# Five of the first group's experts moved ahead of the pooled routing in a one-core vision tower

## The chip, the core and the metric

The kernel runs on one core of one Trainium2 chip. The time is the device time of one execution in microseconds (us). TensorE (PE in the rows) multiplies matrices into PSUM, with weight loads as rows of their own (PEld); VectorE (DVE), ScalarE (ACT) and GpSimd (POOL) do the elementwise work; SyncE (SP) issues DMAs. Each engine runs its instructions in the order in which the program puts them and waits on semaphores where it needs another engine's result.

## The reference, cut to what matters

Sixty-four images become 64 tokens of 64 numbers each, and four layers follow, each an attention-like mixer and a mixture of experts. The change concerns the first layer's experts and a step of the third layer's.

```python
# layer 0 (called n = 0 in the kernel): one routing per IMAGE, from the mean token
logits = jnp.mean(x, axis=1) @ Wr + br
routing_weights = jax.nn.softmax(logits, axis=-1)
expected_loads = routing_weights.sum(axis=0) * (N / B)
scale = jnp.where(expected_loads > capacity, capacity / expected_loads, 1.0)
routing_weights = jax.nn.softmax(routing_weights * scale, axis=-1)
top_w, top_i = jax.lax.top_k(rw_tok, K);  top_w = jax.nn.softmax(top_w, axis=-1)
h = jax.nn.gelu(jnp.einsum('nd,edf->enf', xf, W1) + b1[:, None, :], approximate=False)
y = jnp.einsum('enf,efd->end', h, W2) + b2[:, None, :]
out = jnp.einsum('ne,end->nd', w_dense, y).reshape(B, S, D)
out = _layer_norm(out + x, gamma, beta)
# layer 2: per expert gain ln_g and shift ln_b before the first matrix
xe = xn[None, :, :] * ln_g[:, None, :] + ln_b[:, None, :]
h = jax.nn.gelu(jnp.einsum('end,edh->enh', xe, W1) + b1[:, None, :], approximate=False)
```

All eight experts are computed for every token; the routing only sets the weights with which their outputs are summed. So an expert's output doesn't depend on the routing, and its weight does.

## The kernel before

The tokens lie in four groups g = 0 to 3 of 1024 tokens. The program has three stages. The **front** makes the tokens from the images and runs the first attention, one quarter of the images at a time; its last steps for the last quarter (`attend`, q = 3) are a sum of products, a transpose back, a normalisation (`ln1`) and the transposes that give XM, the tokens with features on partitions, from which the image means are taken. The **pooled routing** (`pooled_pe`, `pooled_act`, `pooled_dve`) is a chain of tiny steps that passes from TensorE to VectorE to ScalarE and back: logits of the means, two softmaxes, the top two experts, a tanh in place of the two-way softmax, and a matmul with a matrix of ones (into bank IB) that spreads each image's weights over the partitions, from where two copies take them to IMGS. Beside it stands the **setup**: 16 matmuls of one column (`setup_pe`) that fold layer 2's shift into the bias `b1_2`, seven small VectorE products for layer 2's mixer, and eight GpSimd products that fold layer 2's gain into `w1_2`.

The **blocks** stage is the rest. A block is one layer's experts for one group, (n, g); it is cut into steps. For layer 0 a step is one expert: `expert_up` (two products, four passes on TensorE), `expert_act` (two Gelus on ScalarE from PSUM), `expert_down` (two products, four passes), `expert_scale` (VectorE: output plus bias, times weight, from PSUM) and `expert_add` (GpSimd adds it into YE; the last expert of a block is added by VectorE in `experts_end`). A function `plan` lays everything out beforehand on a common row of slots, one expert step in a slot: a block's steps run as soon as its tokens are there, a `finish` thread (transpose YE back, residual, normalisations) begins when a block's steps are over, and a mixer thread when its group's finish has come far enough. Banks 5, 6 and 7 of PSUM (RING) serve these threads; banks 0 to 2 hold the up products, 3 and 4 the down products. Each engine's program is written out slot by slot, so the plan fixes every engine's order.

Slots 0 to 31 hold layer 0's 32 steps. After them a block's steps wait for routing, and slots become longer. From slot 73 to slot 200 of the plan a step stands in every slot.

## Time and profile before

| | us |
|---|---|
| median of three runs | 857.08 |
| lowest and highest run | 845.92, 860.18 |
| profiled execution | 855.97 |
| its span, first to last instruction | 854.2 |
| TensorE busy in the span | 698.2 (82%) |
| VectorE, ScalarE, GpSimd busy | 492.8, 441.9, 338.5 |

The span is the profiled execution less 1.8 us around it. Times inside it are counted from its start. The granted clock of TensorE (PEclk) is written as a share of full speed: 1.00 is 2.4 GHz, 0.50 is 1.2 GHz, and over the span its mean is 0.89.

### The profile page before, as it was taken

How to read it: one execution, taken by the hardware profiler on the slowest of the kernel's cores; microseconds unless marked ns; L12 is line 12 of the kernel's file. 1: busy time of each engine (PE TensorE's matmuls, PEld its weight loads, DVE VectorE, ACT ScalarE, POOL GpSimd, SP SyncE). 2: the span in 40 equal slices, each digit the busy share in tenths (PEclk: the TensorE clock that was granted, in tenths of full speed). 3: DMA queues.
4: the chain of work that ended last, by engine and by line, in shares of the span. 5: the costliest groups of instructions: out<-in, count | busy, mean ns of one | idle time of the engine just before them, and what ended most of it. 6: DMA issues, size and time to landing. Idle time of an engine off the chain costs nothing. (4 is left out here: it accounts for less than half of the span.)

```text
span 854.2 us, 13410 instructions
## 1 busy us (share of the span) xinstructions
PE 698.2 (82%) x5068; PEld 281.4 (33%) x5068; DVE 492.8 (58%) x817; ACT 441.9 (52%) x629; POOL 338.5 (40%) x301
## 2 busy tenths in 40 slices
PE   2737976875999975677758999999999999998993
PEld 0204532334223333354344323333333333322220
DVE  0326888845377989756756355242433645566464
ACT  0104768952557643543424555656566565564562
POOL 1004568722666543413261333212123253453664
PEclk9678999985899966879677999999999999998997
DMA  9991125010000031330403012111211232332542
GB/s 230 251 207 31 36 56 168 2 51 26 0 1 1 1 84 30 89 85 17 101 1 78 25 51 52 50 46 29 51 28 51 64 88 74 78 99 77 146 121 54
DMA packets 29696, 58.30 MB, mean 68 GB/s; under 512 B 16896, under 2 KB 17984, under 8 KB 28480
## 3 DMA queue, kind: packets, MB, share of 16 engines
q1 hardware_dynamic: 28768, 56.75, 25.8%
q8 instruction: 41, 0.67, 0.3%
q10 hardware_dynamic: 864, 0.69, 0.3%
q14 instruction: 23, 0.19, 0.1%
HBM read 53.75 MB, written 2.62 MB: 66 GB/s over the span
## 5 line engine op out<-in xcount | busy, mean ns | idle before, releaser
L1048 ACT ACTIVATE BIG<-PS,p_b 128x512 f32<-128x512 f32 x352 | 223.1, 685 | 130.4 <-PE PS L1023 130.0
L1095 POOL TENSOR_TENSOR YE<-YE,BIG 128x512 f32<-128x512 f32 x124 | 163.0, 1315 | 244.3 <-DVE BIG L1081 210.3
L1023 PE MATMUL PS<-XM,p_w 64*128 64x512 f32 x704 | 214.4, 659 | 2.5 <-ACT BIG L1048 2.5
L1035 PE MATMUL PS<-BIG,p_w 128*64 128x512 f32 (+1 forms) x768 | 194.8, 634 | 9.1 <-DVE BIG L1081 5.6
L1081 DVE SCALAR_TENSOR_TENSOR BIG<-PS,p_b2T,BIG 128x512 f32<-128x512 f32 x116 | 85.8, 747 | 147.3 <-PE PS L1035 135.2
L1023 PEld LDWEIGHTS PS<-XM,p_w 64*128 64x128 f32 x704 | 61.1, 192 | 101.1 <-ACT BIG L1048 58.0
L1035 PEld LDWEIGHTS PS<-BIG,p_w 128*64 128x64 f32 (+1 forms) x768 | 35.7, 136 | 143.8 <-issue 85.6
L773 POOL TENSOR_TENSOR BIG<-p_w,WORK 128x768 f32<-128x768 f32 (+2 forms) x22 | 36.9, 1693 | 19.8 <-ACT p_w L710 10.8
L344 POOL TENSOR_SCALAR LNS<-LNS 128x8 f32<-128x8 f32 x16 | 3.2, 198 | 104.6 <-DVE LNS L340 104.1
L799 ACT ACTIVATE XT<-XT 128x2048 f32<-128x2048 f32 (+1 forms) x22 | 38.2, 1752 | 8.5 <-DVE XT L773 6.5
L799 ACT ACTIVATE BIG<-BIG 128x2048 f32<-128x2048 f32 (+1 forms) x22 | 38.2, 1752 | 7.3 <-DVE BIG L773 4.2
L344 POOL TENSOR_SCALAR SMALL<-SMALL 128x8 f32<-128x8 f32 x20 | 5.1, 256 | 88.5 <-DVE SMALL L340 87.5
L345 POOL TENSOR_TENSOR SMALL<-SMALL,HALFPOW 128x8 f32<-128x8 f32 x20 | 33.1, 1657 | 1.7
L813 PE MATMUL PS<-XT,p_w 128*32 128x128 f32 (+3 forms) x256 | 24.6, 488 | 10.0 <-ACT XT L799 9.9
L813 PE MATMUL PS<-BIG,p_w 128*32 128x128 f32 (+3 forms) x256 | 23.7, 473 | 10.9 <-ACT BIG L799 10.8
L614 PE MATMUL PS<-BIG,p_rowmap 112*32 112x448 f32 x128 | 19.2, 735 | 15.4 <-DMA BIG<-in_x 15.4
L773 POOL TENSOR_TENSOR XT<-p_w,WORK 128x768 f32<-128x768 f32 (+2 forms) x18 | 29.9, 1669 | 3.9 <-PE PS L813 3.9
L773 DVE TENSOR_TENSOR XT<-p_w,PS 128x1024 f32<-128x1024 f32 (+4 forms) x22 | 29.4, 1356 | 2.5 <-PE PS L813 2.4
L1076 DVE SCALAR_TENSOR_TENSOR BIG<-PS,p_b2T,IMGS 128x512 f32<-128x512 f32 x28 | 20.9, 746 | 15.0 <-PE PS L1035 10.3
L1115 PE MATMUL PS<-p_I,YE 128*128 128x128 f32 x64 | 12.8, 333 | 19.4 <-DVE YE L1105 19.3
L345 POOL TENSOR_TENSOR LNS<-LNS,HALFPOW 128x8 f32<-128x8 f32 x16 | 26.7, 1670 | 1.3
L773 DVE TENSOR_TENSOR BIG<-p_w,PS 128x1024 f32<-128x1024 f32 (+3 forms) x22 | 25.7, 1186 | 0.3 <-PE PS L813 0.2
(268 smaller groups left out, 1005.6 us busy)
## 6 DMA issues: line engine op xcount, KB each, us to landing
BIG<-w_scratch SPq DMA_DIRECT2D x128, 256.0 KB, 3.9
BIG<-in_x SPq DMA_DIRECT2D x8, 1568.0 KB, 17.6
p_w<-in_w SPq DMA_DIRECT2D x2, 1024.0 KB, 4.8
p_w<-in_w SPq DMA_DIRECT2D x3, 512.0 KB, 3.5
h_scratch<-XA SPq DMA_DIRECT2D x32, 32.0 KB, 6.5
LNB<-XA SPq DMA_DIRECT2D x32, 32.0 KB, 2.0
H<-h_scratch SPq DMA_DIRECT2D x8, 128.0 KB, 3.0
out<-H SPq DMA_DIRECT2D x8, 128.0 KB, 2.7
```

Of the source, the lines that this page charges most:

```text
L345: nc.gpsimd.tensor_tensor(stat(st, 3, g), stat(st, 3, g), HALFPOW[:, 0:8], ALU.pow).then_inc(S["rstd"], 1)
L614: ins = nc.tensor.matmul(PS[32 * g:32 * g + 32, b, 0:448], w["rowmap"][:, c, :], IMG[0:112, u % 3, 2 * g:2 * g + 2, c, :], start=c == 0, s ...
L773: return tensor_tensor(gate_view(x)[:, first:first + n], u, c, ALU.add)
L799: nc.scalar.activation(GATE[x % 4][:, 0:n], GATE[x % 4][:, 0:n], ACT.Sigmoid).then_inc(s_gate, 1)
L813: ins = nc.tensor.matmul(PS[32 * g:32 * g + 32, q % 2, 0:8 * ni].rearrange("p (t i) -> p t i", t=8), w["w0"][:, k, :], gate[:, p - first + ...
L1023: nc.tensor.matmul(PS[:, ZBANKS[h % 3], :], w[f"w1_{n}"][r, c * P:(c + 1) * P], XM[r, g * 512:(g + 1) * 512], start=True, stop=True).then_ ...
L1035: ins = nc.tensor.matmul(PS[64 * b:64 * b + 64, YBANKS[o % 2], :], w[f"w2_{n}"][r, c, :], HB[r, k % 2, b * 512:(b + 1) * 512], start=start ...
L1048: nc.scalar.activation(HB[:, k % 2, b * 512:(b + 1) * 512], PS[:, ZBANKS[h % 3], :], GELU[n], bias=w[f"b1_{n}"][:, c:c + 1]).then_inc(s_ha ...
L1076: ins = nc.vector.scalar_tensor_tensor(out=by_image(term), in0=by_image(y), scalar=b2, in1=IMGS[:, e, g, :].unsqueeze(2).broadcast_to([P, ...
L1081: ins = nc.vector.scalar_tensor_tensor(out=term, in0=y, scalar=b2, in1=WB[:, u, 512 * (o % 2):512 * (o % 2) + 512], op0=ALU.add, op1=ALU.mult)
L1095: nc.gpsimd.tensor_tensor(YE[:, m % 2, :], YE[:, m % 2, :], TERM[:, o % 2, :], ALU.add).then_inc(s_termed, 1)
L1115: ins = nc.tensor.transpose(PS[:, b, i * P:(i + 1) * P], YE[:, m % 2, i * P:(i + 1) * P], w["I"][:, :])
```

## The change

Five of block (0, 0)'s eight steps get slots before the blocks stage: three in the last slots of the front (beside the last quarter's normalisation), two inside the pooled routing. Their outputs, and those of the three steps after them, can't be weighted yet. So ScalarE writes output plus bias to SBUF (`early_keep`, tile KEPT), and when IMGS is there VectorE multiplies (`early_scale`), GpSimd adds (`early_add`) and VectorE ends the sum (`early_end`). The finish of block (0, 0) begins at slot 3 in place of 7, and later slots of the plan come five earlier (the last step stands in slot 195 in place of 200). The setup's products leave the pooled routing: they become a thread that starts at slot 33, with TensorE, VectorE and GpSimd in slots 33, 34 and 35. A Gelu of one column (LOADED) ahead of the early steps brings the Gelu table in.

```diff
+        EARLY, AHEAD, EARLY_END, SETUP_FROM = 8, 5, 3, 33
-            at, banks, begin, steps = {}, {}, {}, []
+            at, banks, begin, steps = {}, {}, {}, [c - AHEAD for c in range(EARLY)]
+                if t == EARLY_END:
+                    going.append(["finish", *BLOCKS[0], 0])
+                if t == SETUP_FROM:
+                    going.append(["setup", 0, 0, 0])
+        KEPT = BIG[:, 8832:8832 + 512 * EARLY].rearrange("p (e n) -> p e n", e=EARLY)
         def pooled_pe(pe):
-            pe.wait_ge(s_late, 16 * n_late)
             pe.wait_ge(s_mean, NQ)
...
             ins.then_inc(s_logits, 1)
+            expert_up(pe, AHEAD - 2)
+            expert_down(pe, AHEAD - 3)
             pe.wait_ge(s_probs, 1)
...
-            setup_pe(pe)
+            expert_up(pe, AHEAD - 1)
+            expert_down(pe, AHEAD - 2)
             pe.wait_ge(s_imgw, 1)
...
         def pooled_act(s):
...
+            expert_act(s, AHEAD - 2)
+            early_keep(s, AHEAD - 3)
             s.wait_ge(s_gap, 1)
             nc.scalar.activation(RV[0:64, 5, 0:1], RV[0:64, 3, 0:1], ACT.Tanh, scale=0.5).then_inc(s_tanh, 1)
+            expert_act(s, AHEAD - 1)
+            early_keep(s, AHEAD - 2)
+        def early_keep(s, k):
+            s.wait_ge(s_down, k + 1)
+            nc.scalar.activation(KEPT[:, k, :], PS[:, YBANKS[k % 2], :], ACT.Identity, bias=w["b2T_0"][:, k:k + 1]).then_inc(s_kept, 1)
+        def early_scale(v, o):
+            by_image = lambda x: x.rearrange("p (i t) -> p i t", t=NT)
+            v.wait_ge(s_kept, o + 1)
+            v.wait_ge(s_imgs, 2)
+            nc.vector.tensor_tensor(by_image(YE[:, 0, :] if o == 0 else KEPT[:, o, :]), by_image(KEPT[:, o, :]),
+                                    IMGS[:, o, 0, :].unsqueeze(2).broadcast_to([P, 8, NT]), ALU.mult).then_inc(s_eterm, 1)
+        def early_add(p, o):
...
+            nc.gpsimd.tensor_tensor(YE[:, 0, :], YE[:, 0, :], KEPT[:, o, :], ALU.add).then_inc(s_eadd, 1)
+        def early_end(v):
...
+            nc.vector.tensor_tensor(YE[:, 0, :], YE[:, 0, :], KEPT[:, EARLY - 1, :], ALU.add).then_inc(s_yevac, 1)
         def front_pe(pe):
...
+                if t in EARLY_AT:
...
+                    expert_up(pe, EARLY_AT[t])
+                    if EARLY_AT[t] > 0:
+                        expert_down(pe, EARLY_AT[t] - 1)
         def front_act(s):
...
+                if t == EARLY_FROM - 1:
+                    nc.scalar.activation(LOADED[:, :], w["b3"][:, :], ACT.Gelu)
+                if t in EARLY_AT:
...
+                    expert_act(s, EARLY_AT[t])
+                    if EARLY_AT[t] > 0:
+                        early_keep(s, EARLY_AT[t] - 1)
```

The places below show how each engine's order moves. On TensorE, from the end of the last quarter's attention to the spreading of the image weights, before:

```order
L847 MATMUL PS<-p_I,p_w_3 128x64 x8
L854 MATMUL PS<-p_I,XA 128x128 x4
L399 MATMUL PS<-p_rw,SMALL 32x8 x2
L402 MATMUL PS<-BIG,p_ones 64x8
L456 MATMUL PS<-p_lnb,p_w_2 128x1 x16
L460 MATMUL PS<-p_wkT,p_wqT 64x64 x2
L405 MATMUL PS<-BIG,p_ones 128x512
```

And now the same stretch of TensorE (L872 is the old L854, the transposes that give XM; L411 the old L399, the logits; L416 the old L402, the loads; L420 the old L405; L1056 is `expert_up`, L1070 `expert_down`):

```order
L1070 MATMUL PS<-BIG,p_w_0 64x512 x2
L872 MATMUL PS<-p_I,XA 128x128 x4
L1056 MATMUL PS<-XM,p_w_0 128x512 x2
L1070 MATMUL PS<-BIG,p_w_0 64x512 x2
L411 MATMUL PS<-p_rw,SMALL 32x8 x2
L1056 MATMUL PS<-XM,p_w_0 128x512 x2
L1070 MATMUL PS<-BIG,p_w_0 64x512 x2
L416 MATMUL PS<-BIG,p_ones 64x8
L1056 MATMUL PS<-XM,p_w_0 128x512 x2
L1070 MATMUL PS<-BIG,p_w_0 64x512 x2
L420 MATMUL PS<-BIG,p_ones 128x512
```

Between each two steps of the chain there now stands an expert's up product and the down product of the one before it, and the 16 one-column products are gone. On ScalarE, from the last quarter's squares to the copy of the image weights, before:

```order
L336 ACTIVATE LNB<-XA 128x512
L881 COPY XM<-PS 128x512
L411 ACT_TABLE_LOAD
L411 ACTIVATE BIG<-BIG 64x8 x2
L413 ACTIVATE RV<-RV 64x1
L465 ACTIVATE AW<-PS 128x64
L467 COPY IMGS<-PS 64x256
```

And now on ScalarE (L1083 is the Gelu, L1089 `early_keep`, L899 the copy to XM, L429 the two exponentials, L433 the tanh):

```order
L1083 ACTIVATE BIG<-PS,p_b_0 128x512 x4
L1089 ACTIVATE BIG<-PS,p_b2T 128x512
L1083 ACTIVATE BIG<-PS,p_b_0 128x512 x2
L1089 ACTIVATE BIG<-PS,p_b2T 128x512
L899 COPY XM<-PS 128x512
L429 ACT_TABLE_LOAD
L429 ACTIVATE BIG<-BIG 64x8 x2
L1083 ACT_TABLE_LOAD
L1083 ACTIVATE BIG<-PS,p_b_0 128x512 x2
L1089 ACTIVATE BIG<-PS,p_b2T 128x512
L433 ACTIVATE RV<-RV 64x1
```

The copy to XM, on which the means and so the whole routing wait, now stands behind the third expert's Gelus and the second's `early_keep`, and a table load, two Gelus and a copy stand ahead of the tanh. The third place is VectorE where layer 1's block (1, 1) is routed (L1218 reads its logits, L371 and on find the top two), before:

```order
L329 SCALAR_TENSOR_TENSOR LNB<-SMALL,H 128x512
L1218 TENSOR_TENSOR BIG<-PS,p_rb 128x2x4x8
L371 TENSOR_REDUCE RV<-BIG 128x8
L372 TENSOR_TENSOR BIG<-BIG,RV 128x64
```

And now, with the setup's products in between (L340 is the old L329, L1276 the old L1218):

```order
L340 SCALAR_TENSOR_TENSOR LNB<-SMALL,H 128x512
L486 TENSOR_TENSOR p_b_2<-p_b_2,PS 128x16
L487 TENSOR_SCALAR MIXB<-p_mix 128x3
L491 TENSOR_SCALAR p_wkrv<-p_wkrv,p_mix 128x64
L491 TENSOR_SCALAR p_wkrv<-p_wkrv,MIXB 128x64
L491 TENSOR_SCALAR p_wkrv<-p_wkrv,p_mix 128x64
L491 TENSOR_SCALAR p_wkrv<-p_wkrv,MIXB 128x64
L491 TENSOR_SCALAR p_wkrv<-p_wkrv,p_mix 128x64
L491 TENSOR_SCALAR p_wkrv<-p_wkrv,MIXB 128x64
L1276 TENSOR_TENSOR BIG<-PS,p_rb 128x2x4x8
L382 TENSOR_REDUCE RV<-BIG 128x8
```

On GpSimd, at the same place, eight products of the setup (L499) now follow the adds of block (1, 0):

```order
L1153 TENSOR_TENSOR YE<-YE,BIG 128x512 x5
L499 TENSOR_SCALAR p_w_2<-p_w_2,p_lng 128x256 x8
L355 TENSOR_SCALAR SMALL<-SMALL 128x8
L356 TENSOR_TENSOR SMALL<-SMALL,HALFPOW 128x8
```

Before, these eight stood ahead of all of the blocks' work on GpSimd, and the row of five adds was followed at once by the two rows of the normalisation.

## Rows read from the trace of the kernel before

**Rows 1.** Stretches: length, busy PE, PEld, DVE, ACT, POOL (instructions), granted clock, DMA share, GB/s.
```profile
210.00:220.00 10.00, 10.00 (x24) 3.21 (x24) 2.52 (x10) 4.63 (x8) 7.54 (x8) 0.57 0.00 0
220.00:240.00 20.00, 20.00 (x82) 4.98 (x78) 9.22 (x13) 12.20 (x20) 9.97 (x8) 1.00 0.00 0
...
320.00:340.00 20.00, 10.96 (x88) 5.55 (x85) 19.18 (x39) 5.86 (x10) 7.59 (x6) 0.61 0.10 26
480.00:840.00 360.00, 350.96 (x1918) 115.57 (x1918) 180.88 (x304) 213.16 (x346) 134.99 (x120) 0.99 0.25 68
```
**Rows 2.** Timeline, end of the front: start, duration, engine, line, tiles [idle before, releaser].
```profile
198.05 1.12 PE L854 MATMUL PS<-p_I,XA 128*128 128x128 f32 x4 [6.35 <-DVE XA L364]
...
200.66 0.28 PE L399 MATMUL PS<-p_rw,SMALL 64*32 64x8 f32 x4 [1.49 <-DVE SMALL L912]
```
**Rows 3.** Timeline, the pooled routing.
```profile
202.57 0.38 PE L402 MATMUL PS<-BIG,p_ones 64*64 64x8 f32 x2 [1.64 <-DVE BIG L431]
...
202.88 6.98 PE L456 MATMUL PS<-p_lnb,p_w 64*128 64x1 f32 x32
...
204.25 0.21 ACT L411 ACTIVATE BIG<-BIG 64x8 f32<-64x8 f32 x1 [2.36 <-DVE BIG L427]
...
206.64 0.20 ACT L413 ACTIVATE RV<-RV 64x1 f32<-64x1 f32 x1 [2.19 <-DVE RV L378]
...
208.23 0.68 DVE L446 TENSOR_TENSOR BIG<-p_order,BIG 64x512 f32<-64x512 f32 x1
...
210.20 1.22 PE L405 MATMUL PS<-BIG,p_ones 64*128 64x512 f32 x1
```
**Rows 4.** Timeline, setup on VectorE and the first steps of the blocks.
```profile
212.65 0.15 DVE L474 TENSOR_SCALAR MIXB<-p_mix 128x3 f32<-128x3 f32 x1
212.70 1.28 ACT L1048 ACT_TABLE_LOAD   x1
...
213.81 0.24 DVE L478 TENSOR_SCALAR p_wkrv<-p_wkrv,MIXB 128x64 f32<-128x64 f32 x1
...
214.02 1.27 ACT L1048 ACTIVATE BIG<-PS,p_b 128x512 f32<-128x512 f32 x2
...
218.66 1.13 PE L1023 MATMUL PS<-XM,p_w 64*128 64x512 f32 x4
...
219.72 1.08 PE L1035 MATMUL PS<-BIG,p_w 128*64 128x512 f32 x4
...
235.21 0.66 PE L1115 MATMUL PS<-p_I,YE 128*128 128x128 f32 x4
```
**Rows 5.** Groups of instructions by line: count, busy us, mean ns; idle before.
```profile
L1048 ACT ACTIVATE BIG<-PS,p_b 128x512 f32<-128x512 f32 x352 | 223.1, 685 | 130.4 <-PE PS L1023 130.0
...
L1095 POOL TENSOR_TENSOR YE<-YE,BIG 128x512 f32<-128x512 f32 x124 | 163.0, 1315 | 244.3 <-DVE BIG L1081 210.3
...
L1170 POOL TENSOR_TENSOR H<-H,p_beta 128x512 f32<-128x512 f32 x8 | 11.6, 1445 | 0.0
...
L485 POOL TENSOR_SCALAR p_w<-p_w,p_lng 128x256 f32<-128x256 f32 x8 | 7.5, 943 | 13.6 <-DVE p_b L471 12.9
```
**Rows 6.** Timeline, the routing of block (1, 1).
```profile
322.40 1.06 PE L1199 MATMUL PS<-p_rw,XM 64*128 64x8 f32 x16
...
325.02 3.02 POOL L1095 TENSOR_TENSOR YE<-YE,BIG 128x512 f32<-128x512 f32 x2 [1.42 <-DVE BIG L1081]
...
326.83 0.22 DVE L1218 TENSOR_TENSOR BIG<-PS,p_rb 128x64 f32<-128x64 f32 x1
...
327.34 0.79 DVE L372 TENSOR_TENSOR BIG<-BIG,RV 128x64 f32<-128x64 f32 x1
...
333.97 0.20 POOL L344 TENSOR_SCALAR SMALL<-SMALL 128x8 f32<-128x8 f32 x1 [5.93 <-DVE SMALL L340]
```
**Rows 7.** Timeline, VectorE and GpSimd at the same time, in four places.
```profile
245.43 2.95 POOL L1095 TENSOR_TENSOR YE<-YE,BIG 128x512 f32<-128x512 f32 x2
245.59 1.66 DVE L364 TENSOR_TENSOR XA<-XA,SMALL 128x512 f32<-128x512 f32 x1 [0.66 <-POOL SMALL L345]
...
256.52 0.69 DVE L364 TENSOR_TENSOR XA<-LNB,SMALL 128x512 f32<-128x512 f32 x1 [0.62 <-POOL SMALL L345]
...
302.19 1.65 POOL L345 TENSOR_TENSOR SMALL<-SMALL,HALFPOW 128x8 f32<-128x8 f32 x1
...
302.59 0.22 DVE L375 TENSOR_TENSOR BIG<-RV,p_prio 128x64 f32<-128x64 f32 x1
```
**Rows 8.** Timeline, SyncE's queue: the last of the late parameters' loads is issued.
```profile
145.86 0.43 SPq L1003 DMA_DIRECT2D p_eh<-in_eh  x1
```

More of the change, by code:

```diff
@@ L203, in build @@
         BY_DVE = {o for terms in LAST_TERMS for o in terms}
-        POOL_ADDS = [sum(1 for o in range(x + 1) if OUTPUTS[o][2] > 0 and o not in BY_DVE) for x in range(len(OUTPUTS))]
+        LOADED = sb("LOADED", [P, 1])
+        KEPT = BIG[:, 8832:8832 + 512 * EARLY].rearrange("p (e n) -> p e n", e=EARLY)
+        POOL_ADDS = [sum(1 for o in range(x + 1) if o >= EARLY and OUTPUTS[o][2] > 0 and o not in BY_DVE) for x in range(len(OUTPUTS))]
         STEP_OF = {o: k for k, terms in enumerate(TERMS_AT) for o, e, r, start, stop in terms if stop}
@@ L227, in run, with threads @@
                         self.due = self.slots[offset]
-        def threads(eng, mixers, finish):
+        def threads(eng, mixers, finish, setup=None):
             drains = eng is not nc.tensor
             out = [Thread(("finish", n, g), finish(eng, m, n, g), drains) for m, (n, g) in enumerate(BLOCKS)]
+            if setup:
+                out.append(Thread(("setup", 0, 0), setup(eng), drains))
             for n, g in BLOCKS:
@@ L566, in front_plan @@
                     for _, name, count, until in [y for y in FRONT_CLAIMS[kind] if y[0] == o]:
-                        runs = [FRONT_RING[j:j + count] for j in range(len(FRONT_RING) - count + 1)]
+                        allowed = RING if (kind, i) == ("attend", NQ - 1) else FRONT_RING
+                        runs = [allowed[j:j + count] for j in range(len(allowed) - count + 1)]
                         runs = [r for r in runs if all(held[b] is None and b not in taken for b in r)]
@@ L592, in build @@
         BANKS.update(FRONT_BANKS)
+        BANKS["steps", 0, 0] = (2, 3, 4)
+        EARLY_FROM = FRONT_AT["attend", 0, NQ - 1][8]
+        EARLY_AT = {EARLY_FROM + k: k for k in range(AHEAD - 2)}
         s_img = [sem(f"images_loaded_{i}") for i in range(3)]
@@ L1685, in blocks_pe @@
         def blocks_pe(pe):
[L1686 removed]
+            running = threads(pe, (a1_pe, a2_pe, a3_pe), finish_pe, setup_pe)
             for t in range(SLOTS):
@@ L1718, in blocks_pool @@
                     thread.run(t)
-                if t - 2 in STEP_IN:
+                for o in range(max(1, 2 * t - 2), min(2 * t, EARLY - 1)):
+                    early_add(p, o)
+                if STEP_IN.get(t - 2, 0) >= EARLY:
                     expert_add(p, STEP_IN[t - 2])
```

101 lines of the change are left out of this document (60 added, 41 removed).

## The prediction

> **What bounds the kernel now.** I read the busy time by stretches first. From 480 to 840 us TensorE works 351 of 360 us at full clock [rows 1]: that half of the run is bound by TensorE's expert steps, its work is untouched, and it simply starts sooner or later. So the change is worth what it does to the time at which that stretch begins. Ahead of it I went through the timeline from 181 us. From 190 to 210 us TensorE waits for the last quarter's normalisation (6.35 us idle before the transposes at 198.05) and for the routing's small steps [rows 2, 3]. From 210 to 240 us it is full, at first at half clock (a granted 0.57 from 210 to 220, then 1.00) [rows 1]. From 320 to 340 us VectorE is busy 19.18 of 20 us and TensorE 10.96 [rows 1]: there VectorE's row of small routing steps sets the pace. The change takes work out of the TensorE-bound stretch, lengthens the chain of waits ahead of it, and puts the setup into the VectorE-bound one. These three are the sum.
>
> **The routing chain, step by step.** Its end is the spreading matmul, at 210.20 now [rows 3].
>
> First, the copy to XM stands behind the third expert's Gelus and the second's `early_keep`. These need, after the transposes, an up product and a down product on TensorE. At full clock these take 1.13 and 1.08 us [rows 4], the keep is a ScalarE pass of the Gelu's shape, 0.69 [rows 5], and the transposes gain 0.46 (1.12 at half clock, 0.66 at full [rows 2, 4]): +2.4, and some 0.4 for the hand-overs, +2.8. At half clock the products double, the transposes gain nothing and start 0.5 later, since the first down product is still running: +5.6. TensorE was at full clock only after long stretches of dense work in these rows; the early steps keep it nearly busy from 191 us, so I take +3.3, near the full-clock end. The logits move from 200.66 to 204.0.
>
> Second, an up and a down product stand between logits and loads: 0.28 + 2.21 at full clock against 1.91 now (200.66 to 202.57 [rows 2, 3]), +0.5; at half clock +2.8. I take +0.7.
>
> Third, on ScalarE a table load (1.28), two Gelus (1.27) and a keep (0.69) now come between the second exponential and the tanh [rows 4, 5], 3.3 us with hand-overs, in a gap that is 2.19 long now [rows 3]: +1.2.
>
> Fourth, the one-column products go. They end at 209.86, while the weights are ready at 208.91; with the small product behind them they held the spreading matmul until 210.20 [rows 3]: -1.3.
>
> Sum: +3.9, with ends +3.2 and +8.3. The spreading matmul starts at 214.1 (213.4 to 218.5).
>
> On the third step a page of the Trainium skill speaks against the change. The trace shows a table load of 1.28 us and the Gelu 1.32 us after its start [rows 4], so a switch costs 1.3. The Trainium skill (ScalarE: Activation LUTs, section What ACT_TABLE_LOAD costs, and the rule under Table sets to batch calls by set) gives 1283 ns and a drain of about 1380 ns for every switch. By it the third step would be an estimated 1.4 us longer; the 1.32 us in the row leave no room for the drain, so the row decides.
>
> **From the spreading matmul to the first group's transposes.** Now these are 25.0 us apart (210.20 to 235.21 [rows 3, 4]), in which TensorE does nine steps and a bit. Afterwards TensorE has six slots to fill. At full clock a step is 2.07 to 2.21 us [rows 4], so with the two small matmuls about 14; with the clock at half for the first 6 us, as it now is until past 218 us, about 17. But the finish waits for YE, and this sum runs on VectorE and GpSimd with a new shape: eight products of two SBUF tensors (0.69 each, from the undisturbed row of 256.52 [rows 7]), six GpSimd adds (1.32), the beta addition that GpSimd's order puts ahead of the last add (1.45) and a last VectorE add [rows 5]. A VectorE product with two SBUF tensors waits where a GpSimd add runs: 1.66 us beside adds, 0.69 alone [rows 7]. If they alternate, the sum is 5.5 + 7.9 + 1.4 + 0.7 = 15.5 us, from 2 to 3 us after the spreading matmul; if they overlap fully it is some 13. So the transposes start between 15 and 18.5 us after the matmul; I take 17.2, both limits together. That is 214.1 + 17.2 = 231.3 against 235.21, with one more step (2.07) already done: the stream of steps is 6.0 us ahead. Ends: 214 + 15 gives +8.3 to +9 us, 218.5 + 18.5 gives +0.3.
>
> Nothing between here and 300 us changes but the slot numbers: all is five slots earlier, and apart from two normalisation steps that swap with adds on GpSimd no engine has a new order, so I carry the 6.0 on.
>
> **The setup in its new place.** Before, its GpSimd and VectorE parts ran at 210 to 218 us while both engines had nothing else. At slot 34 VectorE is in the stretch that it bounds. Own work: from 212.65 to 213.81 + 0.24 seven products [rows 4], with the bias addition ahead of them 1.8 to 2 us, all on the path to block (1, 1)'s weights: +2. TensorE: the 16 products took 6.98 us at half clock [rows 3]; at full clock at least 3.5 by the ratio of the two clocks, an estimate. Now it has 3.4 us between the end of the logits (323.46) and the moment at which VectorE reads them (326.83 [rows 6]). That hides 3.5 and not 7.0: 0 to +2.7, and I take 0, since the steps just before run at full clock. GpSimd: eight products of 0.94 [rows 5], one behind the other, 8.2 us. They fit into the time until its next normalisation, since VectorE feeds that no sooner than 7.1 us after 326.83, plus 2 of delay [rows 6]. But they read SBUF beside VectorE's routing. L372 took 0.79 us under the end of an add (325.02 + 3.02 = 328.04) and ends with it [rows 6], while L375 was not held by a GpSimd power of 1.65 us on 8 columns (0.22 [rows 7]). Seven of the routing's operations read two SBUF tensors; if each waits for the product that is running, the chain is 5.2 us longer; if the products don't hold the port, 0. The product of 256 columns lies nearer to the add than to the power, but not each operation meets one, so I take +2.5. Setup in all: +4.5, ends +2 and +10.
>
> **The sum.** 855.97 - 6.0 + 4.5 = 854.5 us for the profiled execution. The median of the three runs is 1.1 above that execution, so the forecast for the median is **855 us**: the change gives back most of what it takes. A difference of 2%, 17 us, is about what a measurement of this kernel can tell from no change, and the three runs before are 14 us apart.
>
> **Rivals.**
>
> *The clock stays up and the port is free.* The early steps keep TensorE at full clock through the routing, +3.2 for the chain, 15 us to the transposes, +8.7 ahead; the setup costs its own 2. For it: only short gaps are left on TensorE from 191 to 205 us. Against: after the second early pair there is nothing for TensorE between the loads and the tanh's end. 857.1 - 8.7 + 2 = 850.
>
> *The setup's GpSimd products hold up the routing of block (1, 1).* This is the other side. The place is the 20 us in which VectorE is busy for 19.18 [rows 1]; the price is 2 + 5.2, and 2.7 more if the one-column products run at half clock as they do now. It decides from the point at which it is dearer than the 6.0 gained: the port alone gives 857.1 - 6.0 + 7.2 = 858, and with the half clock and a chain of +8.3 ahead 857.1 - 1.4 + 9.9 = 866. For it: L372 in its row [rows 6]. Against: L375. The Trainium skill (SBUF — State Buffer, section Who interferes with whom) says that a VectorE instruction with two SBUF inputs and a GpSimd instruction that reads SBUF exclude each other for the whole instruction. By this rule the 858 would come; the add's row agrees with it, and the power's row does not.
>
> *The early steps don't run early.* If up products had to wait for late weights or banks, the chain would be longer with nothing gained: 210.20 + 3.9 and the old 25 us, 861. Against it: the last late load is issued at 145.86 [rows 8], some 45 us before the first early step.
>
> **How the numbers follow.** Forecast (850 to 860 around 855) 0.48; clock and port favourable, 850 with 845 to 853, 0.27; the port at the setup, 858 to 866, 0.22; not early, 0.03. The range that leaves out about a tenth at each end is 845 to 865, which takes in both ends of the chain and the port's full price and the spread of runs. Faster by over 2% would need 840: all five steps' time (10.3 us), the whole half-clock loss of 210 to 218 us and no price at the setup, 0.04. Slower by over 2% would need 874, beyond the sum of all upper ends, 0.03. Within 2%: 0.93.
>
> **What the new profile would show.** The copy to XM behind a keep, about 3 us after it now starts; logits near 204 and the spreading matmul near 214; VectorE's products stretched to 1.3 us and more beside the adds; the first group's transposes near 231. Near 320 us the seven small products ahead of block (1, 1)'s logits and, if the port holds, routing operations of 0.8 to 1 us in place of 0.22 for 8 us. From there to the end all should be shifted by one constant. The prediction is wrong if TensorE's clock falls in other places than I count, or if block (1, 1)'s routing is not what the following stretch waits for, so that the setup costs nothing.

## The result and the profile after

| | before | changed |
|---|---|---|
| median, 20 runs each | 856.88 | 858.37 |
| lowest and highest | 843.21, 864.52 | 851.50, 865.78 |
| profiled execution, span | 855.97, 854.2 | 861.05, 859.3 |

The ratio is 1.0072 (95% interval 1.0045 to 1.0099): slower by less than the 2% that a measurement of this kernel tells, where I had forecast 1.5 us in the change's favour. The ratio leaves out slow executions, more than 1.5% above the fastest of their own kernel, which are 2 of the 20 of the changed kernel and, by its lowest time, 12 of the 20 of the kernel before, so it reads the change as dearer than the medians of all executions do. Those stand 1.5 us apart (ratio 1.0017), while either kernel's executions scatter over 14 to 21 us: no gain shows, and a loss isn't clear of the scatter in them either.

The timeline of the changed kernel, from the last quarter's transposes to the last ones ahead of block (1, 0)'s logits: start, duration, engine, line [idle before, releaser]. These rows answer to [rows 2 to 4].

```profile
199.14 1.12 PE L872 MATMUL PS<-p_I,XA 128*128 128x128 f32 x4
205.45 0.23 PE L411 MATMUL PS<-p_rw,SMALL 64*32 64x8 f32 x4 [2.18 <-DVE SMALL L930]
205.61 2.08 PE L1056 MATMUL PS<-XM,p_w 64*128 64x512 f32 x4
207.62 1.74 PE L1070 MATMUL PS<-BIG,p_w 128*64 128x512 f32 x4
209.29 0.28 PE L416 MATMUL PS<-BIG,p_ones 64*64 64x8 f32 x2
...
217.04 2.07 PE L420 MATMUL PS<-BIG,p_ones 64*128 64x512 f32 x2
...
233.72 0.66 PE L1173 MATMUL PS<-p_I,YE 128*128 128x128 f32 x4 [0.27 <-DVE YE L1107]
...
251.84 0.66 PE L1173 MATMUL PS<-p_I,YE 128*128 128x128 f32 x4 [2.41 <-DVE YE L1163]
...
286.03 1.07 PE L1344 MATMUL PS<-BIG,AW 64*64 64x512 f32 x4 [1.38 <-ACT BIG L1248]
...
294.90 0.66 PE L1243 MATMUL PS<-p_I,XA 128*128 128x128 f32 x4 [2.11 <-DVE XA L375]
```

The last three in the kernel before:

```profile
255.03 0.66 PE L1115 MATMUL PS<-p_I,YE 128*128 128x128 f32 x4
286.28 1.08 PE L1286 MATMUL PS<-BIG,AW 64*64 64x512 f32 x4 [0.33 <-ACT BIG L1190]
290.29 0.66 PE L1185 MATMUL PS<-p_I,XA 128*128 128x128 f32 x4
```

The first group's transposes start at 233.72 in place of 235.21, with one more step behind TensorE, so the lead is there. Then TensorE waits 2.41, 1.38 and 2.11 us at places where the kernel before waited 0, 0.33 and 0; with its other waits that is 7.5 us between these transposes and the logits of block (1, 0), against 4.0 before. The timeline of the changed kernel where block (1, 1) is routed, which answers to [rows 6]:

```profile
323.47 5.35 PE L479 MATMUL PS<-p_lnb,p_w 64*128 64x1 f32 x31
...
328.71 2.04 PE L1257 MATMUL PS<-p_rw,XM 64*128 64x8 f32 x15
329.07 0.17 DVE L486 TENSOR_TENSOR p_b<-p_b,PS 128x16 f32<-128x16 f32 x1 [1.09 <-PE PS L479]
329.34 3.08 POOL L499 TENSOR_SCALAR p_w<-p_w,p_lng 128x256 f32<-128x256 f32 x3 [0.24 <-DVE p_b L486]
330.89 0.23 DVE L1276 TENSOR_TENSOR BIG<-PS,p_rb 128x64 f32<-128x64 f32 x1 [0.34 <-PE PS L1257]
331.67 0.38 DVE L384 TENSOR_TENSOR BIG<-BIG,p_prio 128x64 f32<-128x64 f32 x1
332.60 0.47 DVE L387 SCALAR_TENSOR_TENSOR BIG<-BIG 128x64 f32<-128x64 f32 x1
333.70 0.39 DVE L391 TENSOR_TENSOR BIG<-BIG,p_prio 128x64 f32<-128x64 f32 x1
```

The 16 one-column products take 5.3 us ahead of the logits. VectorE, which in the kernel before was busy with other work up to its first routing operation, now waits 1.09 us for them, does its own eight operations of the setup (L486 to L491), and waits again for the logits (0.34). Beside GpSimd's products three routing operations take 0.38 to 0.47 us in place of 0.22; most are not touched.

**One set of marks for all runs.** Executions differ by some 10 us before the pooled routing begins: VectorE's last layer-norm scale of the front (L364 before, L375 after) starts between 190.7 and 203.0 us, whatever the kernel. So the marks below count from its start. Each is the start of a row: the loads' matmul, the spreading matmul, the first group's transposes, the route logits of blocks (1, 0) and (2, 0) on TensorE, the first routing operation of block (1, 1) on VectorE; the last is the end of the span. R is from the logits of (1, 0) to the routing of (1, 1).

| run | loads | spread | transp. | (1,0) | (1,1) | R | (2,0) | end | median | ratio (95%) |
|---|---|---|---|---|---|---|---|---|---|---|
| before | 5.26 | 12.89 | 37.90 | 99.75 | 129.52 | 29.77 | 251.02 | 656.89 | 856.88 | |
| e12 before again | 5.27 | 12.90 | 39.81 | 101.67 | 131.47 | 29.80 | 251.52 | 656.07 | 849.99 (one) | |
| changed | 11.91 | 19.66 | 36.34 | 100.18 | 133.51 | 33.33 | 255.62 | 661.92 | 858.37 | 1.0072 (1.0045 to 1.0099) |
| e8 changed again | 9.45 | 17.19 | 34.06 | 98.03 | 129.48 | 31.45 | 249.40 | 655.86 | 858.75 | 1.0053 (1.0016 to 1.0090) |
| e1 setup slot 34 | 9.49 | 17.23 | 34.08 | 97.98 | 126.73 | 28.75 | 249.40 | 655.76 | 856.49 | 1.0084 (1.0044 to 1.0124) |
| e2 products twice | 9.46 | 17.20 | 34.06 | 97.99 | 134.73 | 36.74 | 259.91 | 666.29 | 864.69 | 1.0192 (1.0133 to 1.0251) |
| e3 GpSimd late | 11.58 | 19.31 | 36.00 | 99.82 | 133.85 | 34.03 | 255.24 | 661.35 | 857.83 | 1.0077 (1.0042 to 1.0111) |
| e4 setup alone | 5.27 | 11.67 | 38.42 | 100.26 | 133.11 | 32.85 | 253.26 | 657.82 | 858.05 | 1.0102 (1.0067 to 1.0137) |
| e5 products slot 10 | 9.46 | 17.19 | 34.06 | 101.94 | 131.72 | 29.78 | 253.83 | 659.81 | 859.94 | 1.0055 (1.0013 to 1.0098) |
| e6 four early | 6.51 | 14.25 | 32.04 | 95.43 | 128.16 | 32.73 | 250.31 | 656.22 | 858.13 | 1.0014 (0.9961 to 1.0066) |
| e7 finish early | 9.51 | 17.23 | 33.88 | 98.90 | 131.74 | 32.84 | 253.38 | 659.28 | 854.82 | 0.9995 (0.9949 to 1.0040) |
| e9 early alone | 11.92 | 20.23 | 37.89 | 103.53 | 133.40 | 29.87 | 255.75 | 661.84 | 857.26 | 1.0044 (0.9999 to 1.0090) |
| e10 three early | 8.39 | 15.55 | 35.39 | 97.23 | 126.59 | 29.36 | 260.63 | 665.26 | 859.52 | 1.0064 (1.0026 to 1.0102) |
| e11 same, finish early | 8.21 | 15.00 | 35.24 | 104.04 | 133.48 | 29.44 | 265.94 | 669.15 | 868.50 | 1.0151 (1.0088 to 1.0214) |
| e13 e10, GpSimd later | 8.35 | 15.14 | 35.63 | 97.46 | 126.99 | 29.53 | 248.95 | 654.73 | 851.17 | 0.9956 (0.9924 to 0.9988) |
| e14 setup in front | 6.76 | 13.16 | 36.08 | 97.92 | 127.45 | 29.53 | 247.55 | 652.49 | 853.71 | 0.9975 (0.9937 to 1.0014) |

Five comparisons stand in it, each with its own runs of the kernel before: the first; e1 to e4 (median of before 852.40); e5 to e8 (857.84); e9 to e12 (857.89); e13 and e14 (857.14). In the one of e1 to e4 the kernel before ran lower than in all others, so its ratios read some 0.5% high, and I compare those four with each other.

### The profile page after: what moved, and what is told of

It reads as the page before. It is cut to its first block and busy times, and to the rows that moved or that the text cites. A ratio compares the mean times of both kernels' runs of the same rounds, so it can differ in the third digit from the quotient of the medians.

```text
span 859.3 us, 13424 instructions
## 1 busy us (share of the span) xinstructions
PE 711.6 (83%) x5068; PEld 285.5 (33%) x5068; DVE 494.2 (58%) x817; ACT 448.5 (52%) x639; POOL 341.1 (40%) x301
## 5 line engine op out<-in xcount | busy, mean ns | idle before, releaser
L1083 ACT ACTIVATE BIG<-PS,p_b 128x512 f32<-128x512 f32 x352 | 223.3, 686 | 131.4 <-PE PS L1056 131.0
L1153 POOL TENSOR_TENSOR YE<-YE,BIG 128x512 f32<-128x512 f32 x118 | 156.0, 1322 | 245.1 <-DVE BIG L1139 218.5
L1056 PE MATMUL PS<-XM,p_w 64*128 64x512 f32 x704 | 218.4, 671 | 4.1 <-ACT BIG L1083 4.1
L1070 PE MATMUL PS<-BIG,p_w 128*64 128x512 f32 (+1 forms) x768 | 197.5, 642 | 7.4 <-DVE BIG L1139 4.7
L1056 PEld LDWEIGHTS PS<-XM,p_w 64*128 64x128 f32 x704 | 61.5, 195 | 100.0 <-ACT BIG L1083 58.4
L1070 PEld LDWEIGHTS PS<-BIG,p_w 128*64 128x64 f32 (+1 forms) x768 | 36.1, 138 | 145.6 <-issue 93.6
L831 PE MATMUL PS<-XT,p_w 128*32 128x128 f32 (+3 forms) x256 | 24.5, 486 | 10.6 <-ACT XT L817 10.5
L347 ACT ACTIVATE BIG<-LNB 128x512 f32<-128x512 f32 x20 | 12.6, 630 | 23.5 <-DVE LNB L340 18.7
## 6 DMA issues: line engine op xcount, KB each, us to landing
BIG<-in_x SPq DMA_DIRECT2D x8, 1568.0 KB, 16.7
```

Of the source, the lines that this page charges most:

```text
L347: nc.scalar.activation(square, tiles(XC, g) if mid is None else mid, ACT.Square).then_inc(S["squared"], 1)
L831: ins = nc.tensor.matmul(PS[32 * g:32 * g + 32, q % 2, 0:8 * ni].rearrange("p (t i) -> p t i", t=8), w["w0"][:, k, :], gate[:, p - first + ...
L1056: nc.tensor.matmul(PS[:, ZBANKS[h % 3], :], w[f"w1_{n}"][r, c * P:(c + 1) * P], XM[r, g * 512:(g + 1) * 512], start=True, stop=True).then_ ...
L1070: ins = nc.tensor.matmul(PS[64 * b:64 * b + 64, YBANKS[o % 2], :], w[f"w2_{n}"][r, c, :], HB[r, k % 2, b * 512:(b + 1) * 512], start=start ...
L1083: nc.scalar.activation(HB[:, k % 2, b * 512:(b + 1) * 512], PS[:, ZBANKS[h % 3], :], GELU[n], bias=w[f"b1_{n}"][:, c:c + 1]).then_inc(s_ha ...
L1153: nc.gpsimd.tensor_tensor(YE[:, m % 2, :], YE[:, m % 2, :], TERM[:, o % 2, :], ALU.add).then_inc(s_termed, 1)
```

## The experiments

Theory T: the early experts' lead is spent in new waits, and the setup, by TensorE's products, delays block (1, 1). The rivals blame GpSimd's products (G) or the early experts and TensorE's clock (E).

**How far a kernel repeats.** e8 is the changed kernel and e12 the kernel before, both unedited.

> The changed kernel once more, unedited, so that the three others have its time beside theirs on the same chip. The first comparison gave a ratio of 1.0072 (1.0045 to 1.0099); the scatter of single executions is some 1 per cent, so 1.003 to 1.011 is what it can read here.

> The kernel before, unedited, for a second trace: how far its own marks move from one execution to the next when they are counted from VectorE's last layer-norm scale of the front. If the middle of the kernel repeats, layer 2's first logits start 251.0 us after it, as in the first trace, within 1 us; the changed kernel's two traces give 255.6 and 249.4.

The second trace of the kernel before has the loads and the spreading where the first has them, the marks from the transposes to (1, 1) 1.9 us later and the end 0.8 earlier. The second of the changed kernel has the loads 2.5 us earlier and (2, 0) 6.2 earlier. The timeline of e8 between logits and loads:

```profile
210.26 0.23 PE L411 MATMUL PS<-p_rw,SMALL 64*32 64x8 f32 x4 [2.18 <-DVE SMALL L930]
210.42 1.13 PE L1056 MATMUL PS<-XM,p_w 64*128 64x512 f32 x4
211.48 1.08 PE L1070 MATMUL PS<-BIG,p_w 128*64 128x512 f32 x4
212.49 0.28 PE L416 MATMUL PS<-BIG,p_ones 64*64 64x8 f32 x2
```

The stretches from 4 to 12 us behind the front's last scale, of the changed kernel and then of e8 (columns as in [rows 1]):

```profile
201.40:205.40 4.00, 1.87 (x8) 0.20 (x4) 0.69 (x1) 3.02 (x5) 0.00 (x0) 0.90 0.00 0
205.40:209.40 4.00, 3.95 (x14) 1.05 (x14) 1.06 (x6) 0.79 (x2) 0.00 (x0) 0.57 0.00 0
```
```profile
207.00:211.00 4.00, 1.82 (x14) 0.64 (x12) 1.01 (x4) 3.60 (x5) 0.00 (x0) 1.00 0.00 0
211.00:215.00 4.00, 2.82 (x12) 0.68 (x8) 2.39 (x14) 1.13 (x3) 0.00 (x0) 1.00 0.01 2
```

The up and the down product between logits and loads took 2.08 and 1.74 us at a granted 0.57 in one execution, 1.13 and 1.08 at 1.00 in the other. Of the seven traces that have these instructions alike (changed, e1, e2, e3, e5, e7, e8), five have the loads at 9.45 to 9.51 and two at 11.58 and 11.91; e9, which differs only behind the loads, has them at 11.92. So a single pair of traces says little of this change's total; intervals between marks, which repeat, say more.

**e1: the setup one slot later.**

```diff
-        EARLY, AHEAD, EARLY_END, SETUP_FROM = 8, 5, 3, 33
+        EARLY, AHEAD, EARLY_END, SETUP_FROM = 8, 5, 3, 34
```

> The changed kernel with the setup at slots 34 to 36 in place of 33 to 35. On TensorE the 16 one-column products then stand behind the route logits of block (1,1) and one down product, where TensorE has waited for VectorE since before the change (from 328.6 to 333.35 us in the trace of before); VectorE's seven instructions stand behind that block's routing. Theory T (what the trace after says: the products, 5.2 us at half clock, held up those logits and with them the routing by 3.3 us, and the rest of the chain carries that to the end): the routing of (1,1) begins at about 327.9 us in place of 330.9, and the time falls by about 3 us to 855.3 (ratio to the kernel before 0.998). Rival G (GpSimd's eight products, which share a port with VectorE, are what costs): they run as before, one slot later, and the time stays at 858 (ratio 1.007). Rival E (the loss comes from the early experts and their clock, not from the setup): 858 as well.

R falls to 28.75, as T has it, but at (2, 0) e1 and e8 are both at 249.40. TensorE behind the logits of (1, 1):

```profile
324.70 3.57 PE L479 MATMUL PS<-p_lnb,p_w 64*128 64x1 f32 x16
327.71 3.98 PE L479 MATMUL PS<-p_lnb,p_w 64*128 64x1 f32 x18
...
331.78 0.97 PE L1359 MATMUL PS<-XT 64*64 64x64 f32 x28
335.77 1.09 PE L1173 MATMUL PS<-p_I,YE 128*128 128x128 f32 x4 [3.02 <-DVE XT L1416]
```

The products now take 7.0 us, in a wait of about 5; the attention's product (L1359) stands behind them, and the transposes wait for VectorE's use of that product (L1416), where before they waited for YE. What the routing gained was lost again within 12 us. T was right that the setup delayed (1, 1) and wrong in that the next place was free. TensorE's and VectorE's parts moved together here, so e1 can't tell which of them did it.

**e2: the products twice.** One line:

```diff
-            for c in range(16):
+            for c in [*range(16), *range(16)]:
```

> The changed kernel with the 16 one-column products run twice into the same bank, 32 in place of 16; nothing else differs, and what is computed is the same. Theory T: the second 16 stand wholly on the path, since the wait that the first ones replace is used up: the routing of block (1,1) begins 5.2 us later, the time is 858.4 + 5.2 = 863.6 (ratio 1.013). Rivals G and E: TensorE's products aren't what costs, 858 to 859 (ratio 1.007 to 1.008).

From e8 to e2 the routing of (1, 1) moves by 5.25 us (129.48 to 134.73). The products take 10.5 us in place of e8's 3.8, 6.7 more, so most of what is added ahead of those logits stands on the path, and G and E, which gave 0, fall there. It doesn't follow that the first 16 stood on it as well: 1.5 us of the 6.7 cost nothing, and the rows at e4 show why. The time rises by 6.9 against e3, 1.7 more than forecast: (2, 0) is another 5.3 us later, and TensorE had a granted 0.57 from 380 to 392 us, where e8 had 0.99 to 1.00 in the same work.

**e3: GpSimd's products late.** `setup_pool` yields slot 43 in place of 35 (LENGTH of the setup 10, `yield 10`).

> The changed kernel with GpSimd's eight products eight slots later (slot 43 in place of 35), TensorE's and VectorE's part where they were. Theory T: the few VectorE instructions of the routing of block (1,1) that were long beside them (0.38 to 0.47 in place of 0.22 us, four of them, and one of 1.65 in place of 1.41) cost 0.8 us at most; 857.6 to 858.4 (ratio 1.006 to 1.007). Rival G: the whole of the setup's price of 3 us goes or moves, 855 (ratio 0.998), unless the new place costs as much.

R is 34.03 against 33.33, the marks lie within 0.6 us of the changed kernel's to the end. GpSimd's products cost nothing measurable at slot 35; G falls for the changed kernel.

**e4: the setup's move alone,** in the kernel before.

```diff
+                if t == 38:
+                    going.append(["setup", 0, 0, 0])
...
         def setup_pe(pe):
-            pe.wait_ge(s_late, 16 * n_late)
+            yield 0
+            x = ring.claim(pe, ("b1", 0, 0))
```

> The kernel before with the setup's move alone: the 16 products, VectorE's part and GpSimd's part as a thread at slots 38 to 40 (the same place among the steps), none of the early experts. Theory T: the pooled routing gains the 1.3 us by which the products ended behind the image weights, and block (1,1)'s routing loses 3.3 us: 856.9 - 1.3 + 3.3 = 858.9 (ratio 1.002), so that the setup's move alone makes most of the loss. Rival E (the early experts are what costs): 856.9 - 1.3 = 855.6 (ratio 0.998).

The spreading comes 1.22 us earlier, as counted, and R is 3.08 longer: the setup's move alone makes a loss. With the early experts (e3, same comparison) the median is 0.2 lower.

TensorE's products aren't what makes R longer here. In e4, as in e6, e7 and e8, they ran at a granted 0.97 to 1.00 and took 3.7 to 3.8 us, and VectorE waited for none of them. VectorE and GpSimd in e8:

```profile
328.03 3.03 POOL L1153 TENSOR_TENSOR YE<-YE,BIG 128x512 f32<-128x512 f32 x2 [1.42 <-DVE BIG L1139]
329.23 0.69 DVE L340 SCALAR_TENSOR_TENSOR LNB<-SMALL,H 128x512 f32<-128x512 f32 x1
329.84 0.17 DVE L486 TENSOR_TENSOR p_b<-p_b,PS 128x16 f32<-128x16 f32 x1
329.92 1.16 DVE L487 TENSOR_SCALAR MIXB<-p_mix 128x3 f32<-128x3 f32 x1
...
332.52 0.21 DVE L1276 TENSOR_TENSOR BIG<-PS,p_rb 128x64 f32<-128x64 f32 x1
```

The setup's eight operations hold VectorE for 2.7 us (329.84 to 332.52), in each of the four traces; one of them, L487, takes 1.16 us in place of 0.16 and ends with GpSimd's add. Counted on VectorE alone, from the first routing operation of (1, 0) to that of (1, 1), the way is 25.5 us long in both traces of before, 28.5 to 28.6 in these four, and 29.0 and 29.7 in changed and e3, where the products ran at 0.64 and 0.60, took 5.6 and 6.0 us to the last, and VectorE waited 1.4 and 2.0 us for TensorE. So at full clock VectorE's own part is what R grows by, and TensorE's products come into it only where the clock is lower. This is read from the rows; no run moves VectorE's part by itself.

**e9: the early experts alone.** The products and VectorE's part go back to the pooled routing.

```diff
             nc.tensor.matmul(PS[0:64, 6, 0:8], w["ones64"][:, 0:64], RT[0:64, 0, 0, :], start=True, stop=True).then_inc(s_load, 1)
+            setup_pe(pe)
             expert_up(pe, AHEAD - 1)
             expert_down(pe, AHEAD - 2)
```

> The changed kernel with TensorE's and VectorE's part of the setup back in the pooled routing (the 16 products between the loads and up(4), VectorE's scalings and addition ahead of the copy of the image weights); GpSimd's products stay at slot 35. So it is the early experts without the setup's move. All times are counted from VectorE's last layer-norm scale of the front (197.3 us in the trace of before, 192 to 203 us from run to run whatever the kernel). Theory T: the 16 products cost 7 us at half clock, of which 2.5 us lie in a wait of up(4) and 1 us in the wait for the image weights, so the spreading starts 3.5 us later than in the changed kernel and the first group's transposes about as in the kernel before; from the first route logits of layer 1 to the routing of block (1,1) 29.8 us as before, in place of 31.5 to 33.5; at layer 2's first logits +1 us against before, ratio 1.000 to 1.003. Rival E (the early experts and their clock cost the time, not the setup): +4, ratio 1.005 or more.

R is 29.87, as before. But block (1, 0)'s logits are 3.8 us late: the spreading starts at 20.23, TensorE waits 2.40 us at the second group's transposes and 2.11 at L1243 as in the changed kernel, and (2, 0) is 4.7 us late in this trace. So there is a second loss that isn't the setup's move, and my +1 was too low for this execution; some 2.4 us of it are the low clock ahead of the loads (11.92 in place of 9.5), and the ratio can't tell 1.000 from 1.005.

**e6: four early; e7: the first finish one slot earlier.** One line each, e6 first:

```diff
-        EARLY, AHEAD, EARLY_END, SETUP_FROM = 8, 5, 3, 33
+        EARLY, AHEAD, EARLY_END, SETUP_FROM = 8, 4, 3, 34
...
-        EARLY, AHEAD, EARLY_END, SETUP_FROM = 8, 5, 3, 33
+        EARLY, AHEAD, EARLY_END, SETUP_FROM = 8, 5, 2, 33
```

> The changed kernel with four experts early in place of five (up(2), down(1) between the pooled logits and the loads, up(3), down(2) between the loads and the spreading), the first finish and the setup at the same places among the slots as before the change. Theory T (the lead of one more step on TensorE buys nothing, since VectorE's chain sets the second finish, and each early step on the chain of the pooled routing costs): the copy to XM no longer stands behind the third expert on ScalarE, logits, loads and spreading come 2 us earlier than in the changed kernel, block (1,0)'s mixer stands one slot earlier again, and the first route logits of layer 1 start 2 us earlier; 2 us less than the changed kernel (ratio lower by 0.0025). Rival L (the lead on the steps counts): 2.07 us more than the changed kernel.

> The changed kernel with the first group's finish one slot earlier (slot 2 in place of 3), so that block (1,0) stands at the same place among the steps as before the change. TensorE then waits some 2 us at the first transposes, for the additions that end at 233.7 us either way, and one step fewer stands ahead of block (1,0). Theory T (what the five early steps bought was a step of lead that the plan hands back by putting block (1,0) one slot later): the transposes for block (1,0) start 1.5 to 2 us earlier, the time falls by 1.5 to 2 us (ratio lower by 0.002). Rival V (VectorE's work of the second group and the first finish sets that place): no change.

Both put block (1, 0) back where it stood among the steps, and in both the waits between the first transposes and its logits are those of the kernel before, 4.0 us. TensorE in e6:

```profile
243.47 1.08 PE L1070 MATMUL PS<-BIG,p_w 128*64 128x512 f32 x4 [0.52 <-DVE BIG L1134]
246.57 1.14 PE L1056 MATMUL PS<-XM,p_w 64*128 64x512 f32 x2 [0.97 <-ACT BIG L1083]
...
281.41 1.08 PE L1344 MATMUL PS<-BIG,AW 64*64 64x512 f32 x4 [0.33 <-ACT BIG L1248]
```

The stretch from the first transposes to those logits, of before, the changed kernel, e6 and e7 (columns as in [rows 1]; the length less PE's busy time is what TensorE waits):

```profile
235.21:297.06 61.85, 57.89 (x374) 18.80 (x373) 50.99 (x65) 39.01 (x62) 36.31 (x30) 1.00 0.00 1
233.72:297.56 63.84, 56.35 (x365) 18.28 (x365) 51.08 (x66) 37.70 (x60) 37.48 (x31) 0.97 0.00 1
228.82:292.21 63.39, 59.42 (x373) 19.36 (x373) 51.22 (x65) 38.59 (x61) 36.31 (x30) 0.97 0.00 1
235.91:300.92 65.01, 61.05 (x373) 19.95 (x373) 51.22 (x65) 38.59 (x61) 36.31 (x30) 0.95 0.00 1
```

e6 has the loads 2.9 us earlier than e8 and the logits of (1, 0) 2.6 earlier, with one expert less run early and the same steps done ahead of those logits; the step of lead is worth nothing, as T said, and L falls. The setup then takes 3 of it (R 32.73). In e7 one number, the slot of the first finish, takes the waits from 7.5 back to 4.0. Its (1, 0) is all the same 0.9 later than in e8: TensorE waits 1.96 us at the first transposes, runs at 0.57 for the 4 us behind them, and is busy 3.2 us longer than before in the same work, at a granted 0.95 in place of 1.00. The traced execution took 863.25 us, 8 more than e7's median, which is 3.9 below e8's. So e7 decides on the waits, and its trace doesn't show the gain in time that the runs show.

**e5: the products at slot 10,** VectorE's scalings at 36, GpSimd's part at 43 (SETUP_FROM 10, `yield 26`, `yield 33`).

> The changed kernel with the setup cut up: TensorE's 16 products and VectorE's one addition that empties their bank at slots 10 and 11, where TensorE had 0.5 and 2.4 us of waiting at full clock just ahead of the second group's transposes (trace after, 247.8 to 251.8 us); VectorE's seven scalings at slot 36, GpSimd's products at slot 43. Theory T: from the first route logits of layer 1 to the routing of block (1,1) it takes 29.8 us as before, in place of 33.3, and the products cost next to nothing where TensorE waits anyway: 3 us less than the changed kernel beside it (ratio to before lower by 0.0035). Rival L (TensorE's lead on the steps is worth something, so the products cost there what they take, some 3 us at full clock): the same time as the changed kernel.

R is 29.78, but the logits of (1, 0) come 3.9 us later than in e8, and the time doesn't fall. The products take 4.8 us there, TensorE's waits had been 2.9, which leaves 1.9; TensorE's granted clock from the first transposes to those logits was 0.92 in place of e8's 0.98, and I put the rest down to that. For the products L's forecast came true: that wait was no free room.

**e10 and e11: three early, the products back in the routing.** They take the place of up(4)/down(3); GpSimd's part is a thread at slot 43; the plan is that of before less three slots (e11: the finish at 3 in place of 4).

```diff
+        EARLY, AHEAD, EARLY_END, SETUP_FROM = 8, 3, 4, 43
...
             expert_up(pe, AHEAD - 1)
             expert_down(pe, AHEAD - 2)
             pe.wait_ge(s_probs, 1)
...
+            setup_pe(pe)
```

> Three experts early in place of five: up(0), up(1)/down(0) in the front, up(2)/down(1) between the pooled logits and the loads, and where the changed kernel has up(4)/down(3), behind the loads, the setup's 16 products and VectorE's part as before the change; GpSimd's products at slot 43; the plan of all blocks is that of before less three slots, without the extra slot of block (1,0). Theory T (what helps is an early spreading with the outputs already kept, what costs is each early step on the routing's chain, the slot that block (1,0) lost, and the setup ahead of (1,1)'s logits): spreading 14 us after VectorE's last front scale (before 12.9), transposes of the first group 32 us after it (before 37.9), first route logits of layer 1 at 95.5 (before 99.75), routing of block (1,1) at 125.2 (before 129.5), and 4 us less than before at the end: ratio 0.995. Rival L (a step of lead on TensorE is worth its 2.07 us): two steps fewer than in the changed kernel cost 4.1 us of that, ratio 1.000.

> The same with the first group's finish and block (1,0) one slot earlier still (slot 3 in place of 4). Theory T: the additions of the kept outputs on GpSimd and VectorE set when the first transposes can start, so TensorE waits some 2 us there and gains a place of one step for block (1,0): first route logits of layer 1 the same or up to 1 us earlier than with the finish at slot 4, the time within 1 us of it, ratio 0.994 to 0.996. Rival: the wait of 2 us lets the clock fall and costs 2 us more, ratio 0.998.

Up to (1, 1) e10 is 2.9 us ahead of the kernel before, less than the 4.3 forecast; then 8 us are lost. GpSimd, VectorE and TensorE of e10:

```profile
344.95 2.99 POOL L495 TENSOR_SCALAR p_w<-p_w,p_lng 128x256 f32<-128x256 f32 x3
348.03 3.97 POOL L495 TENSOR_SCALAR p_w<-p_w,p_lng 128x256 f32<-128x256 f32 x4
352.09 0.92 POOL L495 TENSOR_SCALAR p_w<-p_w,p_lng 128x256 f32<-128x256 f32 x1
...
355.01 2.67 POOL L1149 TENSOR_TENSOR YE<-YE,BIG 128x512 f32<-128x512 f32 x2
...
356.36 0.75 DVE L1135 SCALAR_TENSOR_TENSOR BIG<-PS,p_b2T,BIG 128x512 f32<-128x512 f32 x1 [9.11 <-POOL YE L1149]
...
359.90 1.11 PE L1169 MATMUL PS<-p_I,YE 128*128 128x128 f32 x4 [12.74 <-DVE YE L1159]
```

GpSimd's products stand ahead of the additions of block (1, 0). In e11 the finish one slot earlier makes the logits of (1, 0) 6.8 us later than in e10: worse than either side expected. Of this, one step that now stands behind the first transposes and not ahead of them makes 2.1, and TensorE's waits, 5.7 us in place of 3.9, make 1.8; the rest goes with a granted clock of 0.95 in place of 1.00.

**e13: GpSimd's part two slots later in e10** (SETUP_FROM 45 in place of 43).

> The run with three early experts and the setup's products back in the pooled routing, with one number changed: GpSimd's eight products at slot 45 in place of 43, which is the place among the steps that they had when they were moved late in the changed kernel. In the run at 43 they filled GpSimd from 344.95 to 353.0 us, ahead of three additions of block (1,0)'s outputs; VectorE then waited 9.1 us for those additions and TensorE 12.7 us at the transposes. Theory Q (the products hold up what is queued behind them on GpSimd): at 45 they stand behind those additions, the 8 us are gone, the routing of block (1,1) is at -2.9 us against before as in that run, (1,2)'s logits at -2.9 in place of +5.2, layer 2's first logits at -2.5; time 2.5 us under before, ratio 0.997. Rival (VectorE or the clock lost those 8 us): (1,2)'s logits stay at +5.

GpSimd and TensorE in e13:

```profile
351.87 2.67 POOL L1149 TENSOR_TENSOR YE<-YE,BIG 128x512 f32<-128x512 f32 x2
354.52 2.25 POOL L495 TENSOR_SCALAR p_w<-p_w,p_lng 128x256 f32<-128x256 f32 x2
...
356.92 1.11 PE L1169 MATMUL PS<-p_I,YE 128*128 128x128 f32 x4 [4.83 <-DVE YE L1159]
```

The additions come first, the wait is 4.83 (before: 4.68 in the trace of before), and the time is 8.4 us lower than e10's: 851.17, where the kernel before took 857.14. It is **faster than both kernels**, by less than 2% but with an interval below 1, ratio 0.9956 (0.9924 to 0.9988). In its trace (2, 0) is 2.1 us ahead, forecast 2.5. Theory Q holds.

**e14: the products in the front's wait,** two experts early.

```diff
         def front_pe(pe):
...
-                    expert_up(pe, EARLY_AT[t])
...
+                    setup_pe(pe)
...
         def pooled_pe(pe):
...
+            expert_up(pe, 0)
             pe.wait_ge(s_probs, 1)
...
+            expert_up(pe, 1)
             pe.wait_ge(s_imgw, 1)
```

> The setup's 16 products in the wait that TensorE had in the front (before: 6.35 us idle ahead of the last transposes to XM), where the changed kernel put its first two early experts; VectorE's addition of them ahead of the pooled logits' first use; of the experts only up(0), between the pooled logits and the loads, and up(1), between the loads and the spreading, run early, down(0) behind the spreading. No Gelu stands on ScalarE ahead of the copy to XM. GpSimd's products late (slot 46), the plan that of before less two slots. Theory T (the place of the setup costs, and the early part pays only as far as the spreading is early and the kept outputs are added while TensorE works): logits as early as before, 3.4 to 4 us after VectorE's last front scale, spreading at 13 to 14, the first transposes 32 to 33 us after it (before 37.9 and 39.8), routing of block (1,1) and layer 2's first logits 4 to 5 us earlier than before, ratio 0.994 to 0.996. Rival L (the number of steps that run early is what pays): two steps early in place of five, no better than before, ratio 1.000 to 1.005.

Spreading at 13.16, R 29.53, (2, 0) 3.5 and 4.0 us earlier than in the two traces of before: T's place. The first transposes are at 36.08, not 32 to 33; TensorE waits 1.5 us for YE there, and what held YE was not followed. The ratio 0.9975 (0.9937 to 1.0014) can't tell it from the kernel before, but two early experts are not worse than five; L falls again.

## Why the prediction was wrong

**The step that failed** is "all is five slots earlier ..., so I carry the 6.0 on". Not all is five slots earlier: the first finish and the first steps of block (1, 0) come only four earlier. The extra step behind TensorE is the same slot seen from the other side. Measured, the lead of TensorE's steps at the first transposes was 3.6 us in the first trace (1.56 and a step of 2.07) and 5.9 in e8, as forecast. At the logits of (1, 0), where all the kernels have done the same steps, it was -0.4 and 1.7 in place of 6.0. TensorE handed some 4 us back, nearly all in waits of 2.4, 1.4 and 2.1 us for VectorE and ScalarE. That the slot does it is shown by e6 and e7, which have the old place and none of these waits. The logits are 4.3 us ahead of before in e6 and 0.9 in e7, and what is missing there against the first transposes, 1.5 and 3.2 us, is what TensorE was busy longer in the same work at the lower clock.

**The chain** was mis-sized for one of two cases. I gave +3.9 for the spreading, ends +3.2 and +8.3; it is +4.3 in five of seven traces and +6.4 to +6.8 in two, by the clock between logits and loads. The 17.2 us from spreading to transposes were 16.7 and 16.9. So the first transposes in e8, 3.84 us earlier, are the 3.9 that I had counted without the extra step.

**The setup** was right in two parts and too dear in the third. I took +4.5: VectorE's own work 2, TensorE 0, the port 2.5. R grows by 3.0 to 4.3 us in five of the six traces with the setup at that place among the steps and by 1.7 in e8; counted on VectorE alone it is 2.9 to 3.1 at full clock and 3.5 and 4.2 where the clock was lower. At full clock VectorE's own work is 2.7 of it and TensorE's products cost 0, as I had them; at the lower clock VectorE waits 1.4 to 2.0 us for them. GpSimd's products cost nothing measurable (e3) in place of 2.5; the three routing operations in the rows after cost 0.6 together. The rule of the Trainium skill (SBUF — State Buffer, Who interferes with whom) that I had as a rival gave 858, the right number, by a mechanism that these rows don't bear out: of the routing's operations beside the products only three were longer, by 0.25 us at most.

**The sum.** -6.0 + 4.5 = -1.5 became, from before to (2, 0), +4.6 in the first pair of traces and -1.6 in e8, and +1.5 in the medians. 854.5 and the 1.1 for the median are 855.6, which I wrote as 855. The range, 20 us wide, holds the 858.37, which is little merit where executions scatter as far; the gain that I forecast isn't there. That e8's -1.6 is near the sum's number is luck: at (1, 1) e8 is 0.04 us ahead, and the 1.6 come behind it, in a stretch that took 121.5 us in the first trace of the kernel before and 120.0 in its second. The stretch from (2, 0) to the end is 404.5 to 406.5 us in all the table's kernels but e11 (403.2), so what lies behind it has a part of 2 us at most.
